# Statistics moved behind the first value tiles, sum slots renamed, first value split behind the scores

### What does this kernel compute?

```python
q = (layernorm(x) @ Wq + bq).reshape(B, L, 8, 4, 128)
k, v = split(ctx @ Wkv + bkv, 2)             # 8 heads of 128 each
attn = softmax(einsum('blkgd,bmkd->bkglm', q, k) * scale)
x = x + einsum('bkglm,bmkd->blkgd', attn, v).reshape(B, L, 4096) @ Wo + bo
f = layernorm(x)
probs = softmax(f @ router_w.T + router_b)
gates = the two largest of probs, normalised
h = einsum('nd,erd->ner', f, A)
x = x + einsum('ner,eor->no', h * gates[:, :, None], Bm) * SCALING
```

### What does the change do?

VectorE's order: the statistics of x tiles 8 to 15 move from behind value tiles 3 and 5 to behind value tile 7 and the first key product, their first normalisations two key products later. Elsewhere in the start the normalisation of a tile moves from behind another tile's low part to ahead of it. GpSimd splits the first key weights before it takes the first root. The sums take other slots of `parts`, so the waits for the last stores change. In `opening`, the split of the first values (ScalarE, GpSimd) and of some output weights moves back.

```diff
 def start_vector_order(order):
-    after = {("V", 0, 3): [("S", 8)], ("V", 0, 5): [("S", 12)], ("V", 0, 6): [("n", 8), ("n", 12)],
+    after = {("V", 0, 7): [("S", 8)], ("K", 0, 0, 0): [("S", 12)], ("K", 0, 0, 2): [("n", 8), ("n", 12)],
              ("V", 1, 3): [("n", 10), ("n", 14)],
...
+    before = {}
     for run in runs:
         for a, b in zip(run, run[2:]):
-            after["x", a] = [("n", b)]
+            before["x", a] = [("n", b)]
...
-        steps += [name] + after.get(name, [])
+        steps += before.get(name, []) + [name] + after.get(name, [])
@@ slot_of
             if name == "c21":
-                return parts[:, 6 if r == 0 else 0, :]
-            return parts[:, {"x": 0, "c11": 0, "y": 2, "w": 2, "c12": 2, "z": 4, "c22": 4}[name] + r, :]
+                return parts[:, 4 if r == 0 else 5, :]
+            return parts[:, {"x": (5, 6), "c11": (5, 6), "y": (2, 0), "w": (2, 0), "c12": (2, 0), "z": (1, 3),
+                             "c22": (1, 3)}[name][r], :]
@@ w_combos
-                parts[:, 3, :], parts[:, 6, :], parts[:, 4, :], parts[:, 5, :])
+                parts[:, 0, :], parts[:, 4, :], parts[:, 1, :], parts[:, 3, :])
@@ GpSimd, opening
                 split_wo(STEPS, [0])
+                query_low(0, "c22", 0)
                 values_low(0)
-                query_low(0, "c22", 0)
+                query_low(0, "c12", 0)
                 split_wo(STEPS, [1])
-                query_low(0, "c12", 0)
@@ GpSimd, start
+            split_wo(0, range(KC))
             root("x", 8)
-            split_wo(0, range(KC))
             root("x", 12)
@@ ScalarE, opening
-                act.wait_ge(kv_stored[0], stored[0])
                 first_product(0, 0, 0)
-                act.wait_ge(kv_stored[1], stored[1])
+                act.wait_ge(kv_stored[6], stored[6])
                 first_product(0, 0, 1)
                 keys_high(0)
                 query_high(0, "c11", 0)
                 query_high(0, "c11", 1)
-                split_wo(STEPS, [0])
-                values_high(0)
                 query_high(0, "c21", 0)
                 query_high(0, "c21", 1)
+                split_wo(STEPS, [0])
                 query_high(0, "c22", 0)
                 copy_half(0, 0)
+                values_high(0)
                 split_wo(STEPS, [1])
@@ VectorE, opening
                 y_sum(0, 0, 0)
-                dve.wait_ge(kv_stored[3], stored[3])
+                dve.wait_ge(kv_stored[0], stored[0])
                 y_sum(0, 0, 1)
                 query_sum(0, 0, "c11", 0)
                 query_sum(0, 0, "c11", 1)
+                dve.wait_ge(kv_stored[1], stored[1])
+                z_sum(0, 0, 0, 0)
+                dve.wait_ge(kv_stored[3], stored[3])
+                z_sum(0, 0, 0, 1)
                 dve.wait_ge(kv_stored[4], stored[4])
-                z_sum(0, 0, 0, 0)
-                z_sum(0, 0, 0, 1)
-                dve.wait_ge(kv_stored[6], stored[6])
                 query_sum(0, 0, "c21", 0)
```

### What does the profiler show before the change?

One profiled execution on the slowest core, in us unless ns is written; L12 is line 12 of the kernel. 1 busy time (PEld: TensorE's weight loads), 2 busy tenths in 40 slices (PEclk: granted clock), 3 DMA queues, 4 the chain that ended last, 5 costly groups with the idle time before them and its releaser, 6 DMA issues.

```text
span 1068.2 us, 17316 instructions
## 1 busy us (share of the span) xinstructions
PE 1038.2 (97%) x5409; PEld 852.4 (80%) x5409; DVE 805.1 (75%) x1420; ACT 557.2 (52%) x1314; POOL 674.2 (63%) x563
## 2 busy tenths in 40 slices
PE   8999999989999999999999999999999999999996
PEld 6788887767888888888888888888888888887884
DVE  4454355459987888798779878887887797788986
ACT  3032203247766675666567566656665565565420
POOL 0285337758876786678678757876786677584300
PEclk9999999999999999999999999999999999999998
DMA  8636963986382736365463728264654547250013
GB/s 306 197 121 207 340 202 106 366 287 238 110 320 91 284 114 247 141 216 216 147 243 110 283 93 311 98 255 142 222 177 186 209 144 256 100 158 11 2 40 118
DMA packets 85657, 197.99 MB, mean 185 GB/s; under 512 B 10560, under 2 KB 43368, under 8 KB 70384
## 3 DMA queue, kind: packets, MB, share of 16 engines
q1 hardware_dynamic: 83072, 181.73, 48.9%
q10 hardware_dynamic: 2544, 15.73, 3.7%
HBM read 161.78 MB, written 35.65 MB: 185 GB/s over the span
## 4 chain that ended last, share of the span: by engine, by line
PE 83%; DVE 6%; DMA 5%; POOL 2%; issue 1%; ACT 1%; SPq 1%; ACTq 0%; DVEq 0%
PE banks L1673 25%; PE banks L1674 23%; PE banks L1675 23%; PE banks L1813 5%; PE banks L1796 3%; PE banks L1797 3%; DMA values_dram<-parts 2%; DMA v_raw<-values_dram 1%; PE banks L1698 1%; DMA keys_dram<-parts 1%; DVE stats L1229 1%; DMA raw<-in_L_xattn_Wq_dram 1%; POOL w_l L590 1%; DMA parts<-in_L_xattn_bkv_dram 1%; POOL wo_l L590 0%
## 5 line engine op out<-in xcount | busy, mean ns | idle before, releaser
L1673 PE MATMUL banks<-wo_h,xo 128*128 128x512 f32 x512 | 205.1, 401 | 0.0
L1674 PE MATMUL banks<-wo_l,xo 128*128 128x512 f32 x512 | 200.9, 392 | 0.0
L1675 PE MATMUL banks<-wo_h,xo 128*128 128x512 f32 x512 | 200.4, 391 | 0.0
L590 POOL TENSOR_TENSOR qT_l<-parts,qT_h 128x512 fp32r<-128x512 f32 x128 | 165.2, 1297 | 52.8 <-ACT qT_h L817 52.8
L1673 PE MATMUL banks<-xo,w_h 128*128 128x512 f32 x448 | 178.9, 399 | 4.7 <-ACT parts L875 4.7
L1674 PE MATMUL banks<-xo,w_h 128*128 128x512 f32 x448 | 175.6, 392 | 0.0
L1675 PE MATMUL banks<-xo,w_l 128*128 128x512 f32 x448 | 174.4, 389 | 0.0
L590 POOL TENSOR_TENSOR xo<-sT,xo 128x512 fp32r<-128x512 f32 (+1 forms) x72 | 102.5, 1423 | 75.5 <-ACT xo L817 75.5
L1154 DVE TENSOR_TENSOR xo<-banks,xo 128x512 fp32r<-128x512 f32 (+1 forms) x156 | 100.8, 665 | 25.2 <-ACT xo L817 24.6
L1302 DVE SCALAR_TENSOR_TENSOR parts<-banks,g_bias,parts 128x512 f32<-128x512 f32 x128 | 94.7, 741 | 28.6 <-PE banks L1675 26.2
L1673 PEld LDWEIGHTS banks<-wo_h,xo 128*128 128x128 f32 x512 | 96.9, 189 | 23.6 <-issue 0.4
(11 more groups left out here) (145 smaller groups left out, 2274.6 us busy)
## 6 DMA issues: line engine op xcount, KB each, us to landing
xo<-x_dram SPq DMA_DIRECT2D x105, 1024.0 KB, 5.0
x_dram<-xo ACTq DMA_DIRECT2D x14, 1024.0 KB, 11.6
values_dram<-parts SPq DMA_DIRECT2D x64, 128.0 KB, 2.5
keys_dram<-parts SPq DMA_DIRECT2D x32, 256.0 KB, 4.5
k_raw<-keys_dram SPq DMA_DIRECT2D x32, 256.0 KB, 4.9
raw<-in_L_xattn_Wo_dram SPq DMA_DIRECT2D x8, 1024.0 KB, 8.0
v_raw<-values_dram SPq DMA_DIRECT2D x64, 128.0 KB, 4.0
raw<-in_L_xattn_Wkv_dram SPq DMA_DIRECT2D x7, 1024.0 KB, 6.6
```

Source lines behind the costliest of these rows:

```text
L590: return nc.gpsimd.tensor_tensor(dst, src, high_part.bitcast(F32), ALU.subtract)
L1673: mm(dst, stat[0], mov[0], start=start, stop=False)
L1674: mm(dst, stat[0], mov[1], start=False, stop=False)
L1675: return mm(dst, stat[1], mov[0], start=False, stop=stop)
```

### How fast was the old version?

| | before |
|---|---|
| time, median of 3 runs | 1066.92 us (1066.81 to 1067.96) |
| profiled execution: time, span | 1070.41 us, 1068.2 us |
| PE busy | 1038.2 us (97%) |
| DVE, ACT, POOL busy | 805.1, 557.2, 674.2 us |
| mean granted TensorE clock | 0.992 |
| DMA | 197.99 MB, mean 185 GB/s |

### Faster or slower?

Change in run time: -0.74%.

The changed kernel takes 1060.33 us (median of 5 runs, 1057.46 to 1060.89) against 1067.82 us for the kernel before, run beside it (median of 5 runs): 7.5 us faster, a ratio of 0.9926 with a 95% interval of 0.9909 to 0.9943. The profiled execution took 1060.89 us at a span of 1058.7 us. The profiled execution of the kernel before was the slower side of its runs (1070.41 us), so distances between the two traces come out some 2 us larger than the medians.

A forecast was written before the change was run, and what follows sets the result against it. TensorE, busy 97% of the span, was taken as the bound, so only idle spots and slowed stretches could be won: 5.8 + 4.7 - 1.5 = 9 us, giving 1058 us, between 1054 and 1062.5.

The forecast's parts named there:

- The start: Start: moving statistics behind the eighth value tile removes TensorE's 2.58 and 1.47 us idle spots plus 1.7 us slowed clock, 5.8 us.
- the clock was counted as a fixed price: Start, after the first idle spot: granted clock 0.66 for 5 us, so about 1.7 us go if nothing idles instead.
- Normalising ahead: Normalising an x tile before a low part: worth between nothing and 1 us.
- The seam to attention: Seam: TensorE lost 4.7 us; renamed, the first copy's slot has no late store, where ScalarE's copy had waited 9.63 us.
- The value split behind the scores: Seam, ScalarE: it stood 4.23 us before the value split; moved behind the scores, the split blocks no query.
- A wait before the scores: Before the first scores: a wait should remain, as GpSimd still has five low parts to make; no size given.
- new waits on transfers: Seam: transfer engines were full (share 1.02 and 1.07), so 1.5 us were taken off the gain.
- the forecast's way to no gain: Seam: value and block loads land no earlier, clock falls, all given back, about 1068 us; within 0.2% given 0.05.

### Why was the prediction right, and which of its steps were not?

The prediction gave 9 us of gain, 1058 us in a range of 1054 to 1062.5; the change gave 7.5 us (ratio 0.9926, interval 0.9909 to 0.9943), a time of 1060.33 us. The gain is made of two parts of about equal size that add up: with the early statistics alone, which take two waits of TensorE out of the start, the kernel took 1065.44 us against 1069.95 (ratio 0.9962), and with the changed opening alone, which takes out waits ahead of the first scores of attention, 1065.58 us (ratio 0.9962). Within the opening it is the later value split that carries the time: with the old slots put back into the changed kernel the ratio was 0.9928, the same as with the new ones, and with the value split put back alone it was 0.9976 (1066.96 us against 1069.95).

That the sum came so near was in part luck. The slots, which had the price of the waits ahead of the scores, brought nothing alone, and the split, which had none, brought about 5 us; and the start gave less than its 5.8 us (4.5) while the opening, priced 4.7 less 1.5 us, gave more (4.4).

**The start, predicted 5.8 us, was right in the trace and mis-sized in the time.** TensorE's two idle spots (2.58 and 1.47 us) and the slowed clock went, and the eighth value product came 6.0 us earlier. One thing made less of it: the early tiles meet a new wait of 1.50 us where the normalisation of an x tile stands behind another tile's low part. A second may have: the clock was counted as a fixed price, yet with the start's order unchanged and idle spots of 1.92 and 1.53 us another trace kept the full clock from 27 to 32 us (granted 1.00 instead of 0.66). By themselves the early statistics brought 4.5 us.

**Normalising ahead, predicted as 0 to 1 us, was an answer to part of that new wait.** With it TensorE waits 0.49 us at that tile in the changed kernel, and up to 1.10 us in the four other traces that have it. What remains ends with the low part itself, which waited for ScalarE, and ScalarE had stood 21.5 us for a load of weights. The lead near the end of the start (the matmul at 180.26 us before) is 5.9 to 6.2 us in four traces with the normalisation ahead, 4.5 us in a fifth that met another wait (0.45 us at 154.79 us), against 4.6 us without it. It was not run alone, so about 1.5 us is a reading of the traces; the measured times leave nothing for it (the two halves, both without it, add up to 0.0076, and the change is 0.0074), with an uncertainty of almost 3 us.

**The seam to attention, predicted 4.7 us from the renamed slots, is the step that failed.** TensorE's idle time of 2.55 and 2.17 us ahead of the first scores did go: the stretch from 200 to 209 us is busy 9.00 of 9. With the other changes the first scores came 6.4 us earlier still than the start's lead makes them, and this lead did not last. The largest part of what it lost went to the next thing to land: the second unit's keys, asked for behind three loads of 1 MB and with the transfers full (share 1.01 to 1.07), took 19.11 us and landed at 231.6 us, 1 us behind the last of those three. ScalarE waited 2.75 us for them, VectorE's y sum stood behind the exponents that ScalarE made late, and TensorE waited 1.91 us. With the old slots put back the first scores were 4.5 us later, the same keys were in no one's way, and the time was the same (1062.81 us, ratio 0.9928). The Trainium skill, in DMA: Bandwidth & Descriptors, under Queues, rings and completion order, says that on each DMA engine descriptors of a ring are consumed in ring order. The traces agree: issued ahead of the three block loads the same load took 13.1 us, ScalarE took the keys at 227.35 us without a wait, and the kernel took 1058.8 us, a ratio of 0.9897. Even so 1.8 of 13.1 us of lead were lost behind the scores, 0.84 us of it in a wait before the first products with the values that the view puts on no engine. With that load order the renamed slots are worth about 3.8 us (1062.6 us with the old ones, ratio 0.9932; the two intervals touch at 0.9916 and 0.9917).

**The value split behind the scores was given no figure of its own, and needed the largest.** The first scores need the queries made from the sums c21 on ScalarE, and these stood behind a split that waits for the value load. The prediction read that wait as 4.23 us, its size before; it was as short as that only because the copies ahead of it were late too. With the new slots and the split in its old place ScalarE stood 12.07 us before it, TensorE 7.86 us before the scores, and the clock fell to a mean of 0.53 behind that: all that the slots had won was lost. So two waits lay one behind the other on ScalarE, and the trace before showed only what the second added to the first.

**A wait before the scores was to remain; it was 0.22 us.** The five low parts that GpSimd makes for them ended at 218 us, just as TensorE came to the scores.

**1.5 us were taken off for new waits on transfers.** The traces show 4.0 us given back between the first scores and the first products with the values (230.60 and 247.82 us in the trace before): more than twice the size, and mainly on the keys, where the forecast's way to no gain had named the values and blocks. That way, by which all would be given back, did not come.

**Trace and medians.** The two traces differ by 9.5 us, the medians by 7.5 us; the profiled execution of the kernel before lay 3.5 us above its first median of 1066.92 us; the slowed clock in its start may be part of that, which no run here shows.

What stays open: how often the clock falls behind idle spots of about 2 us, and with that the last 1 to 2 us of each half; the share of the normalisation, and of the moved splits of output weights and of the c12 query on GpSimd, none of which was run alone.

### What carries over to other kernels?

When two waits lie one behind the other on an engine that works in order, price the removal of each with the other still there: here the first store wait was worth nothing while the load behind it stayed in its place. Follow a lead to where it ends: a stage that starts earlier asks for its transfers earlier, and if the transfers are already full, the small load that is issued behind big ones can become the new limit, as the keys did here; put first, it cost nobody a wait. And statistics that nobody needs for 20 us belong behind the low parts that TensorE needs at once: moved alone they brought 4.5 us.

### What did the runs show of the hardware?

TensorE's granted clock fell behind short idle spots in some executions and not in others. Behind idle spots of 2.58 us (start, kernel before) the next 5 us had 0.66; behind 1.92 us in another trace 1.00. In the opening, spots of 2.41 and 1.83 us left it at 1.00 in one trace, and spots of 1.83 and 0.52 us were followed by 0.59 over 6 us in another. At one matmul every kernel stands idle 1.98 or 1.99 us: behind it the clock averaged 0.72 over 6 us in four of the eight traces, the one before among them, and 1.00 in the other four. The longest spot, 7.86 us, was followed by 0.53 over 5 us. Of the two levels, 1.2 and 2.4 GHz, a mean of 0.53 to 0.66 is mostly the lower one. The Trainium skill, in TensorE: Matmul & The Clock Gate, under What's actually happening, has these two states and calls the slow one the default that activity releases; the traces agree in that all the falls named here came behind idle time.

A load of 256 KB, issued behind three of 1 MB with the transfers full (share 1.01 to 1.07), took 19.11 us to land; issued ahead of the three it took 13.1 us.
